# Small array products of an attention kernel, ordered by array tile instead of by channel chunk

### Which function is being tuned?

```python
qkv = (gn(x) @ w_qkv.T).reshape(B, T, N, 3, H, hd)      # B, T, N, C = 4, 32, 98, 384; H = 12, hd = 32
qkv = jnp.transpose(qkv, (3, 0, 4, 2, 1, 5))
q, k, v = (qkv[0], qkv[1], qkv[2])
attn = jnp.einsum('bhnqd,bhnkd->bhnqk', q, k) * scale
attn = jnp.where(causal_mask, -jnp.inf, attn)
attn = jax.nn.softmax(attn, axis=-1)
out = jnp.einsum('bhnqk,bhnkd->bhnqd', attn, v)
out = jnp.transpose(out, (0, 3, 2, 1, 4)).reshape(B, T, N, C)
return x + out @ w_proj.T + b_proj
```

### What does the change do?

In `score` and in `attend` the loop over the three chunks moves from the outermost place to the innermost. Each array tile then has its three products one after the other before the next array tile begins. Operands, destinations, the number of products, and the waits ahead of and the signal behind each function stay as they are.

```diff
-                for c in range(KC):
-                    for q in range(n // T):
-                        for r in range(PAIR):
+
+                for q in range(n // T):
+                    for r in range(PAIR):
+                        for c in range(KC):
                             at = slice(HALF * r, HALF * r + HALF)
                             to = t % 2 * KC * HALF + c * HALF
                             mm = pe.matmul(s_bank[T * q:T * q + T, r, to:to + HALF],
...
-                for c in range(KC):
-                    for h in range(HC):
-                        head = c * HC + h
-                        for r in range(max(1, n // HALF)):
+                for h in range(HC):
+                    for r in range(max(1, n // HALF)):
+                        for c in range(KC):
+                            head = c * HC + h
                             at, wide = slice(HALF * r, HALF * r + min(n, HALF)), min(n, HALF)
                             to = t % 2 * KC * HALF + c * HALF
                             mm = pe.matmul(o_bank[HD * h:HD * h + HD, r, to:to + wide],
```

### What does the profiler show before the change?

How to read it: one execution, slowest core, us unless ns; L and a number is a source line. 1 busy time by engine, 2 the same in 40 slices (tenths; PEclk the granted TensorE clock), 3 DMA queues, 4 the chain that set the end, 5 groups by cost and what they waited for, 6 DMA issues and landing times.

```text
span 121.9 us, 3943 instructions; the slowest of 8 cores (120.0 to 121.9 us)
## 1 busy us (share of the span) xinstructions
PE 105.8 (87%) x1670; PEld 95.3 (78%) x1670; DVE 75.4 (62%) x164; ACT 58.3 (48%) x109; POOL 62.0 (51%) x70
## 2 busy tenths in 40 slices
PE   0010599999999999999999999999999999999990
PEld 0010346889999999888898889999999999887890
DVE  1057749579119840399155946983995699787542
ACT  4036799399750973346773523871641440230200
POOL 7849981220002990089449962890695289162000
PEclk9999999999999999999999999999999999999999
DMA  2999999950002000000000000000000000500464
GB/s 64 215 268 308 322 311 330 328 211 3 5 3 48 6 0 0 5 0 0 5 5 3 0 5 5 0 5 0 5 0 5 5 0 0 202 0 5 194 250 153
DMA packets 3617, 9.98 MB, mean 82 GB/s; under 512 B 560, under 2 KB 1552, under 8 KB 3600
## 3 DMA queue, kind: packets, MB, share of 16 engines
q1 hardware_dynamic: 3600, 9.74, 25.1%
HBM read 7.18 MB, written 2.41 MB: 79 GB/s over the span
## 4 chain that ended last, share of the span: by engine, by line
PE 85%; DMA 8%; DVE 2%; SPq 1%; POOL 0%; issue 0%; ACT 0%; DVEq 0%; ACTq 0%
PE acc L388 32%; PE acc L383 17%; PE acc L385 16%; DMA x_all<-in_x 8%; PE s_bank L402 6%; PE o_bank L421 6%; PE acc L430 5%; PE o_bank L340 3%; DVE raw L633 2%; PE acc L370 1%; SPq L307 1%; POOL rstd L791 0%; ACT w_hi L540 0%; DVE x_all L606 0%; DVE var L693 0%
## 5 line engine op out<-in xcount | busy, mean ns | idle before, releaser
L739 POOL TENSOR_TENSOR probs<-probs,peak 128x384 f32<-128x384 f32 (+1 forms) x13 | 10.8, 832 | 34.4 <-DVE peak L573 34.4
L746 POOL TENSOR_TENSOR p_pair<-probs,inv_pair 128x768 f32<-128x768 f32 (+1 forms) x13 | 19.3, 1484 | 2.2 <-DVE inv_pair L582 0.9
L571 DVE TENSOR_TENSOR probs<-s_bank,mask 128x384 f32<-128x384 f32 (+1 forms) x13 | 7.2, 550 | 18.0 <-PE s_bank L402 18.0
L388 PE MATMUL acc<-x_hi,w_hi 128*128 128x386 f32 (+3 forms) x72 | 17.1, 344 | 0.3 <-ACT w_hi L540 0.3
L388 PE MATMUL acc<-x_lo,w_hi 128*128 128x386 f32 (+3 forms) x72 | 16.9, 344 | 0.0
L388 PE MATMUL acc<-x_hi,w_lo 128*128 128x386 f32 (+3 forms) x72 | 16.8, 341 | 0.0
L496 ACT ACTIVATE k_pair<-acc,k_bias,parity 128x384 f32<-128x384 f32 (+2 forms) x24 | 14.6, 673 | 2.6 <-PE acc L388 2.3
L388 PEld LDWEIGHTS acc<-x_hi,w_hi 128*128 128x128 f32 x72 | 12.7, 189 | 1.2 <-issue 0.5
L388 PEld LDWEIGHTS acc<-x_hi,w_lo 128*128 128x128 f32 x72 | 12.6, 189 | 0.8
L388 PEld LDWEIGHTS acc<-x_lo,w_hi 128*128 128x128 f32 x72 | 12.6, 189 | 0.8
L755 POOL TENSOR_TENSOR x_all<-x_all,v_bias 128x384 f32<-128x384 f32 (+1 forms) x13 | 13.2, 1017 | 0.0
(11 more groups left out here) (89 smaller groups left out, 198.9 us busy)
## 6 DMA issues: line engine op xcount, KB each, us to landing
w_raw<-in_w SPq DMA_DIRECT2D x4, 576.0 KB, 14.5
x_all<-in_x SPq DMA_DIRECT2D x2, 576.0 KB, 7.0
out<-x_all SPq DMA_DIRECT2D x2, 576.0 KB, 3.0
x_all<-in_x SPq DMA_DIRECT2D x2, 512.0 KB, 12.2
x_all<-in_x SPq DMA_DIRECT2D x1, 768.0 KB, 9.8
x_all<-in_x SPq DMA_DIRECT2D x3, 256.0 KB, 12.7
out<-x_all SPq DMA_DIRECT2D x1, 768.0 KB, 3.4
x_all<-in_x SPq DMA_DIRECT2D x1, 432.0 KB, 10.8
```

What stands on the lines that cost most here:

```text
L388: mm = pe.matmul(dst, ws[wi][:, KINDS.index(kind), k, e * P:(e + 1) * P], xs[xi][:, k, last - n:last], **flags)
L739: pool.tensor_tensor(p, p, peak[0:n, t % 2, :].unsqueeze(2).to_broadcast([n, H, T]), ALU.subtract).then_inc(shifted, 1)
L746: pool.tensor_tensor(p_pair[t % 2][0:n], probs[t % 2][0:n].unsqueeze(2).to_broadcast([n, H, PAIR, T]), inv_pair[0:n, t % 2].unsqueeze(3).t ...
```

### What were the times without the change?

| what | value |
|---|---|
| median of 3 runs | 122.87 us (122.84 to 123.11) |
| the profiled execution: time, span | 123.61 us, 121.9 us |
| TensorE (PE) products, weight loads (PEld) busy | 105.8 us, 95.3 us |
| VectorE (DVE), ScalarE (ACT), GpSimd (POOL) busy | 75.4 us, 58.3 us, 62.0 us |
| instructions of `score` (L402), `attend` (L421) on PE | 588, 600 |

### What did the forecast say?

The prediction took TensorE to bound the kernel where the change acts. A loss of 0.54 us for a token tile, times 24.75, made about 13 us, giving 136 us, range 122.5 to 160.

### What happened to the run time?

Change in run time: +13.2%.

| what | before | after |
|---|---|---|
| median | 122.86 us | 139.19 us (139.15 to 139.72) |
| ratio | | 1.132, 95% interval 1.131 to 1.134 |
| span of the profiled execution | 121.9 us | 137.5 us |
| TensorE (PE) busy | 105.8 us | 121.9 us |
| VectorE, ScalarE, GpSimd busy | 75.4, 58.3, 62.0 us | 75.5, 58.2, 62.1 us |

A forecast was written before the change was run, and what follows sets the result against it.

The forecast's parts named there:

- TensorE bounds the stage, so the whole loss goes into the end: Score and attention products: TensorE holds 85% of the chain that ended last, with no idle before them; changes go nearly whole into the end.
- An array tile is held for 67 ns by one instruction: Small products of 64 columns: estimated at 67 ns each, from 133 ns for a full-array float32 product of 128 columns.
- About four instructions fit at an array tile, turns of 134 ns: Six instructions in a row on one array tile: about four held, so turns of 134 ns, 1.07 us for a token tile.
- 0.54 us lost for a token tile, 13 us in all: Scores and attention: 1.07 us for a token tile against 0.53, 0.54 us lost, times 24.75 token tiles' worth about 13 us.
- The other side: Small products: queues hold everything, changing array tile partly sets the 11 ns; a tenth saved gives about 121.6 us; faster 0.10.

### Why was the prediction right, and which of its terms was too small?

The time was forecast as slower, 136 us in a range of 122.5 to 160, and 139.19 us was measured, 16.3 us above before. **The main cause is shown: one array tile takes in four product instructions at once, one running and three waiting, and the issue is in order, so the fifth stops the issue to all eight.** A float32 product is two instructions. The three chunks in a row are six, so two of six stand in the way, for 142 ns, before the next array tile gets its first: 23.7 ns an instruction, while the order of before went round all eight array tiles at 11 ns. With four instructions in a row instead of six, the next array tile began after 14 ns, before the second instruction of the first had started: four are taken in without a stop. With twelve in a row, in the scores alone, eight stand in the way, and the trace shows 477 ns for a run, 39.8 ns an instruction. The limit belongs to the array tile and not to the whole engine: in the kernel before, eight array tiles had each begun their first instruction within 47 ns, 33 ns before any second one started, so at least seven second instructions, which stand ahead of the last first one in the program, were waiting at once.

- *TensorE bounds the stage, so the whole loss goes into the end.* Right: four token tiles of scores and attention took 4.84 us instead of 2.22, and all such stages together 16.2 us more, of 16.3 measured. The other engines' busy times moved by at most 0.1 us.
- *An array tile is held for 67 ns by one instruction.* Too long: the traces show 56 ns from start to start on one array tile, and 80 ns for the first step after it was idle. The 67 ns were half of 0.8 us / 6, the busy time of six full-array product instructions of 128 columns, and that busy time also holds the run-out of the last one, 275 ns from start to modelled end. Their starts in the trace of before are 112 ns apart, and half of that is 56.
- *About four instructions fit at an array tile, turns of 134 ns.* The count was a guess that no row showed, between all six held, where nothing would have changed, and none held, some 53 us more; it came out as four. A turn is 80 + 56 + 6 = 142 ns, so the two errors in the length nearly cancel. Both were luck.
- *0.54 us lost for a token tile, 13 us in all.* The mis-sized term: 2.62 / 4 = 0.66 us. The scores rose by the turns, from 1.07 to 2.27 us for two token tiles, 0.60 for one. Attention rose more, from 1.15 to 2.57 us: the next full-array product starts 146 ns behind the last small one in both kernels, and after the change the last array tile still has three instructions to start, 56 ns apart, when the issue is done.
- *The other side: changing the array tile might cost something, and longer runs save it.* It fell: with twelve in a row there were fewer such changes, and the scores slowed further.

Rivals were tried by order alone. Staying on one row half and one PSUM bank (a part of the memory that products are written to) for 24 instructions, with four array tiles by turns, took 124.20 us beside 123.17, so no bank or row half explains 16 us. Two array tiles by turns, which names as few array tiles in a stretch as the change does, took 127.64 us, so it is the run on one array tile that counts. Two chunks in a row, which is four instructions, took 125.14 us: nearly free, as the queue says, but not quite. The trace of that run has a pause at the 33rd to 36th instruction of a stage, each of which starts 27 ns behind the modelled end of the instruction 32 places before it. That reads as a limit of 32 product instructions under way; no run tested it alone, and the 2 us stay open to that extent.

The Trainium skill, page TensorE: Matmul & The Clock Gate, section The mechanism, has a 64-deep reorder window that lets tiles overlap. The traces are in line with 64 as an upper limit, if the 32 product instructions and their 32 weight loads are counted together. They differ on its reach: a window of 64 alone would have room for all six of an array tile with their weight loads, and here the issue stopped at four.

### What carries over to other kernels?

When small products share the array by tiles, issue them round all the tiles and count instructions, not products: a float32 product is two. Two in a row on each of the eight array tiles in turn were best here, and four in a row cost 2 us; with two in a row on only two array tiles by turns it was 4.5 us, and with six in a row 16 us. In the runs of six and twelve, every instruction beyond four held up the issue by 56 ns or more, while the other array tiles ran dry. A group whose busy time grows while the mean of one instruction stays has lost overlap, and the starts of single instructions then show who waits for whom.

### What did the hardware show that I had not expected?

- Product instructions on different array tiles start out of program order. After the change the first attention instruction starts at 66.02 us, ahead of four score instructions that precede it in the program, at 66.04 to 66.18 us. In the kernel before, the first eight starts of a stage, 6.7 ns apart and each recorded with 240 ns, read as the first instructions of eight array tiles, each ahead of the second of the tile before it, which follows 80 ns behind its first. The Trainium skill, page TensorE: Matmul & The Clock Gate, section The mechanism, has products in program order in start and end; for starts on array tiles these traces differ, and the measurement decides. Ends are modelled in the profile, so nothing is said of them.
- The issue can stand still while most array tiles are empty: after the change a new array tile begins only every 142 ns and its six starts spread over 304 ns, so two or three of the eight have work at a time. The profile shows PE busy without a gap in that stretch (4.84 of 4.84 us): busy PE does not tell how many array tiles work.
